# A graph network's first attention layers: two heads of one node tile per step, with the mix transposed

**Profiler page.** How to read it: one execution, slowest core, us unless ns; L and a number is a source line. 1 busy time by engine, 2 the same in 40 slices (tenths; PEclk the granted TensorE clock), 3 DMA queues, 4 the chain that set the end, 5 groups by cost and what they waited for, 6 DMA issues and landing times.

```text
span 1476.5 us, 24266 instructions
## 1 busy us (share of the span) xinstructions
PE 1391.4 (94%) x9001; PEld 1243.1 (84%) x9001; DVE 692.3 (47%) x2029; ACT 462.1 (31%) x1053; POOL 152.4 (10%) x137
## 2 busy tenths in 40 slices
PE   7998999999989999988899999899999988999997
PEld 6996786777889999878799999789998767888886
DVE  8996342423443322379742322287534236443432
ACT  4555442433413222133223233165431110111111
POOL 3000000000000000067300000054310010000000
PEclk9999999999989999976989999895559989899998
DMA  3000000000036566000055664000001000545441
GB/s 95 2 1 23 7 1 28 0 0 8 1 130 214 203 204 212 9 15 1 1 200 201 203 224 143 1 1 1 1 1 58 1 15 1 212 173 185 170 175 70
DMA packets 18587, 117.74 MB, mean 80 GB/s; under 512 B 2477, under 2 KB 3457, under 8 KB 7507
## 3 DMA queue, kind: packets, MB, share of 16 engines
q1 hardware_dynamic: 17024, 110.64, 21.4%
q0 software_dynamic: 1488, 6.08, 1.5%
HBM read 116.08 MB, written 0.64 MB: 79 GB/s over the span
## 4 chain that ended last, share of the span: by engine, by line
PE 81%; DVE 11%; issue 4%; ACT 2%; POOL 1%; DMA 1%; SPq 0%; POOLq 0%; DVEq 0%; ACTq 0%
PE PS L757 16%; PE PS L771 11%; PE PS L605 8%; PE PS L546 8%; PE PS L559 7%; PE PS L587 5%; PE PS L596 5%; PE PS L719 5%; PE PS L735 4%; PE PS L538 4%; DVE KT L1552 3%; DVE C L1219 2%; PE PS L724 2%; PE PS L637 2%; PE PS L678 1%
## 5 line engine op out<-in xcount | busy, mean ns | idle before, releaser
L757 PEld LDWEIGHTS PS<-XB,WA 128*128 128x128 f32 (+1 forms) x1904 | 228.8, 191 | 13.9 <-issue 7.7
L757 PE MATMUL PS<-XB,WA 128*128 128x128 f32 (+1 forms) x1904 | 237.7, 284 | 2.6 <-ACT XB L1018 1.3
L546 PE MATMUL PS<-ident 128*128 128x128 f32 x1304 | 197.2, 310 | 1.7 <-ACT HT L1050 1.7
L546 PEld LDWEIGHTS PS<-ident 128*128 128x128 f32 x1304 | 181.6, 221 | 3.4 <-issue 2.4
L605 PE MATMUL PS<-VS,PT 125*125 125x64 f32 (+1 forms) x1200 | 179.8, 305 | 0.0
L605 PEld LDWEIGHTS PS<-VS,PT 125*125 125x125 f32 x1200 | 179.8, 234 | 0.0
L771 PE MATMUL PS<-WB,HT 128*128 128x256 f32 x748 | 175.1, 384 | 0.0
L771 PEld LDWEIGHTS PS<-WB,HT 128*128 128x128 f32 x748 | 136.8, 190 | 21.5 <-issue 5.6
L1033 ACT ACTIVATE HT<-PS,WA 128x128 f32<-128x128 f32 x272 | 85.3, 365 | 163.3 <-PE PS L757 163.3
L596 PE MATMUL PS<-ident,C 125*125 125x125 f32 x600 | 112.2, 328 | 18.2 <-ACT PT L946 18.0
L946 ACT ACTIVATE PT<-PS 125x625 f32<-125x625 f32 x120 | 82.5, 688 | 143.4 <-PE PS L596 143.4
(11 more groups left out here) (277 smaller groups left out, 1704.7 us busy)
## 6 DMA issues: line engine op xcount, KB each, us to landing
WB<-in_l_w SPq DMA_DIRECT2D x34, 1024.0 KB
WA<-in_l_w SPq DMA_DIRECT2D x17, 1364.0 KB, 5.9
WA<-in_l_w SPq DMA_DIRECT2D x17, 1030.0 KB, 4.8
WA<-in_l_w SPq DMA_DIRECT2D x17, 1028.0 KB, 4.9
WB<-in_l_w SPq DMA_DIRECT2D x17, 640.0 KB
GQK<-in_l_wqk POOLq DMA_DIRECT2D x3, 512.0 KB, 3.9
GVS<-in_l_wvs POOLq DMA_DIRECT2D x3, 512.0 KB, 4.5
rows<-in_rows POOLq DMA_DIRECT2D x1, 1511.7 KB, 11.0
```

Source lines behind the costliest of these rows:

```text
L546: pe.matmul(bank, ident[:, :], ident[:, :], start=True, stop=True)
L757: last = pe.matmul(HB[j % 2][0:w, k * SLOTS:(k + 1) * SLOTS], WA[s][:, f * n1 + at:f * n1 + at + w], XB[:, s, f, :], start=(f == 0), stop= ...
```

**Timings so far.**

- median of 3 runs: 1479.22 us (1476.87 to 1480.15)
- profiled execution, its own time: 1478.15 us
- its span: 1476.5 us
- TensorE busy (its weight loads): 1391.4 us, 94% (1243.1 us, 84%)
- VectorE, ScalarE, GpSimd busy: 692.3 us, 462.1 us, 152.4 us
- chain that ended last, by engine: TensorE 81%, VectorE 11%, issue 4%, ScalarE 2%
- stages of the first network, us from the span's start: counting of edges to about 127, attention 148.7 to 213.7, between layers to 241.0, attention to 309.2, between layers to 336.2, attention to 401.2

**Reference program.**

```python
def _transformer_conv(x, src, dst, Wq, bq, Wk, bk, Wv, bv, Ws, bs):
    q = (x @ Wq + bq).reshape(N, H, Dh)
    k = (x @ Wk + bk).reshape(N, H, Dh)
    v = (x @ Wv + bv).reshape(N, H, Dh)
    score = jnp.einsum('ehd,ehd->eh', q[dst], k[src]) / np.sqrt(Dh)
    m = jax.ops.segment_max(score, dst, num_segments=N)
    ex = jnp.exp(score - m[dst])
    denom = jax.ops.segment_sum(ex, dst, num_segments=N)
    alpha = ex / denom[dst]
    msg = alpha[:, :, None] * v[src]
    out = jax.ops.segment_sum(msg, dst, num_segments=N)
    return out.reshape(N, H * Dh) + x @ Ws + bs

for i in range(L):                       # L = 3
    x = _transformer_conv(x, src, dst, Wq[i], bq[i], Wk[i], bk[i], Wv[i], bv[i], Ws[i], bs[i])
    if i < L - 1:
        x = jax.nn.relu(_batch_norm(x, bn_gamma[i], bn_beta[i]))   # over the nodes
```

**Modification.** Work of the first network now goes by pairs: the two heads that lie in the same 128 partitions of the queries and keys, ten pairs per layer. The scores of the two heads alternate, one reading partitions 0 to 63 and the other 64 to 127, into different PSUM banks. The query is scaled by -0.125, so that the masked operation is a minimum and its result is directly the bias of the exponential (scale -1). GpSimd divides the probabilities by their denominators before the transposes. In the mix, the values (125 x 64) are the weights and the transposed probabilities (125 columns) stream; the two heads write partitions 0 to 63 and 64 to 127 of one PSUM region, to which two matmuls with the skip weights have already written the skip product. The result is thus transposed already: ScalarE copies it with the skip bias into `ZT`, from which the statistics and the next layer's input are taken; only the last layer turns it back. The copies out of the transposes are shared between ScalarE and VectorE. The skip columns leave the value projection (256 columns in place of 512), and all four query and key projections have PSUM banks of their own. The warming matmuls inside attention are gone and 24 stay between layers. The weights of all three layers are loaded at the start, into buffers that are idle then. The loops over layers are unrolled. Around this, the first layer norm is spread over blocks of the edge counting, and the logarithms of the counts are taken tile by tile. The core of the diff (first the buffers, GpSimd, TensorE, then ScalarE, then VectorE):

```diff
+        P4 = c_space[:, 0:4 * N].rearrange("p (a n) -> p a n", a=4)
+        low = sb("low", [R, 4])
+        ZT = SG
+        bsT = sb("bsT", [P, LAYERS * KC])
...
+        spare = [WA[1], WB[1]]
+        L0QK = [GQK[:, :, :, :]] + [w[:, 0:4 * D].rearrange("p (q c d) -> p q c d", q=2, c=KC) for w in spare]
+        L0VS = [GVS[:, :, :]] + [w[:, 4 * D:8 * D].rearrange("p (c d) -> p c d", c=KC) for w in spare]
...
+        FOUR = [PS[0:R, 4 + h, 0:4 * R].rearrange("p (s n) -> p s n", n=R) for h in range(2)]
+        FIFTH = PS[0:R, 6, 0:2 * R].rearrange("p (s n) -> p s n", n=R)
+        MIXED = [PS[:, 7, c * P:c * P + R] for c in range(KC)]
+        BACK = PS[0:R, 7, D:2 * D]
+        SKIPS = PS[:, 5, D:D + LAYERS * KC]
...
             def layer_weights(i):
-                pool.dma_start(GQK[:, :, :, :], a["l0_wqk"][i]).then_inc(in_graph_w, 16)
-                pool.dma_start(GVS[:, :, :], a["l0_wvs"][i]).then_inc(in_graph_w, 16)
+                pool.dma_start(L0QK[i], a["l0_wqk"][i]).then_inc(in_l0w[i], 16)
+                pool.dma_start(L0VS[i], a["l0_wvs"][i]).then_inc(in_l0w[i], 16)
...
-            with pool.Fori(0, LAYERS - 1) as i:
-                pool.wait_ge(vs_ready, i * T + T)
-                layer_weights(i + 1)
-                power(FRS[:, :], FVE[:, :], P, bn_var, i + 1, bn_rstd)
+
+            def l0_scale(i, p):
+
+                g = 10 * i + p
+                t, c = divmod(p, KC)
+                for h in range(2):
+                    pool.wait_ge(l0_rden, 2 * g + h + 1)
+                    x = P4[:, 2 * (g % 2) + h, :]
+                    nc.gpsimd.tensor_scalar(x, x, rden[:, t, 2 * c + h:2 * c + h + 1], None, ALU.mult).then_inc(l0_scaled, 1)
+
+            for i in range(LAYERS):
+                for p in range(10):
+                    l0_scale(i, p)
+                if i < LAYERS - 1:
+                    power(FRS[:, :], FVE[:, :], P, bn_var, i + 1, bn_rstd)
...
+            def l0_queries(i):
+                if i == 0:
+                    pe.wait_ge(xt_ready, 2)
+                else:
+                    pe.wait_ge(l0_xt, 2 * i)
+                pe.wait_ge(in_l0w[i], 32)
...
+                for j, (q, m) in enumerate([(1, 0), (0, 0), (1, 1), (0, 1)]):
+                    wide(flat[:, j * 1024:(j + 1) * 1024], [L0QK[i][:, q, c, m * 128:(m + 1) * 128] for c in range(KC)],
                          [XT[:, c, :] for c in range(KC)], P, qk_ready)
+
+            def l0_values(i):
+                pe.wait_ge(qk_done, 4 * i + 4)
                 for t in range(T):
-                    if t >= 2:
-                        pe.wait_ge(vs_done, T * i + (t - 1))
+                    if t == 4:
+                        pe.wait_ge(vs_done, T * i + 1)
                     for c in range(KC):
-                        last = pe.matmul(Y[t % 2][0:R, :], XT[:, c, t * R:(t + 1) * R], GVS[:, c, :],
+                        last = pe.matmul(PS[0:R, 4 + t % 4, 0:D], XT[:, c, t * R:(t + 1) * R], L0VS[i][:, c, 0:D],
                                          start=(c == 0), stop=(c == KC - 1))
                     last.then_inc(vs_ready, 1)
-                pe.wait_ge(qk_done, 4 * i + 4)
-                pe.wait_ge(vs_done, T * i + T)
+
+            def l0_score(i, p):
+
+                g = 10 * i + p
+                t, c = divmod(p, KC)
+                if p < KC:
+                    pe.wait_ge(qk_done, 4 * i + 2 * p + 2)
+                if g >= 1:
+                    pe.wait_ge(l0_masked, 2 * g)
+                for lo, w in SPLITS:
+                    for h in range(2):
+                        r = slice(64 * h, 64 * h + 64)
+                        last = pe.matmul(H[h][0:R, lo:lo + w], QT[r, c, t * R:(t + 1) * R], KT[r, c, lo:lo + w],
+                                         start=True, stop=True)
+                        if lo > 0:
+                            last.then_inc(l0_scored, 1)
+
+            def l0_turn(i, p):
+
+                g = 10 * i + p
+                if p == 0:
+                    pe.wait_ge(vs_done, T * i + T)
+                for h in range(2):
+                    pe.wait_ge(l0_scaled, 2 * g + h + 1)
+                    if g >= 1:
+                        if h == 0:
+                            pe.wait_ge(l0_copied_a, 2 * g - 1)
+                        else:
+                            pe.wait_ge(l0_copied_v, g)
+                    for s in range(4):
+                        last = pe.transpose(FOUR[h][:, s, :], P4[:, 2 * (g % 2) + h, s * R:(s + 1) * R], ident[0:R, 0:R])
+                    last.then_inc(l0_turned, 1)
+                if g >= 1:
+                    pe.wait_ge(l0_copied_a, 2 * g)
+                for h in range(2):
+                    last = pe.transpose(FIFTH[:, h, :], P4[:, 2 * (g % 2) + h, 4 * R:5 * R], ident[0:R, 0:R])
+                last.then_inc(l0_turned, 1)
+
+            def l0_mix(i, p):
+
+                g = 10 * i + p
+                t, c = divmod(p, KC)
+                if c == 0 and i * T + t >= 1:
+                    pe.wait_ge(l0_zt, 2 * (i * T + t))
+                    if i == LAYERS - 1 and t >= 1:
+                        pe.wait_ge(l0_out, t)
+                for k in range(KC):
+                    pe.matmul(MIXED[c], L0VS[i][:, k, D + c * P:D + (c + 1) * P], XT[:, k, t * R:(t + 1) * R],
+                              start=(k == 0), stop=False, skip_group_check=True)
+                pe.wait_ge(l0_copied_a, 2 * g + 2)
+                pe.wait_ge(l0_copied_v, g + 1)
+                for s in range(T):
+                    for h in range(2):
+                        at = (2 * c + h) * 64
+                        last = pe.matmul(MIXED[c][64 * h:64 * h + 64, :], VS[:, s, at:at + 64], PT[:, h, s, :],
+                                         start=False, stop=(s == T - 1), skip_group_check=True)
+                last.then_inc(l0_mixed, 1)
...
+            def l0_turn_back(t):
+
+                pe.wait_ge(l0_zt, 2 * ((LAYERS - 1) * T + t + 1))
+                for c in range(KC):
+                    last = pe.transpose(BACK[:, c * P:(c + 1) * P], ZT[:, c, t * R:(t + 1) * R], ident[:, :])
+                last.then_inc(l0_back, 1)
...
-            keep_warm(PS[:, 7, 0:128], 4)
-            l0_project(0)
-            turn_counts()
-            with pe.Fori(0, LAYERS - 1) as i:
-                attention(20 * i, T * i, 4, 64, True)
-                turn(Z, i + 1, tile_out, T * i + T)
-                keep_warm(PS[:, 4, 256:384], 20)
-                l0_project(i + 1)
-            attention(20 * (LAYERS - 1), T * (LAYERS - 1), 4, 64, True)
+            for i in range(LAYERS):
+                l0_queries(i)
+                if i == 0:
+                    pe.wait_ge(qk_done, 2)
+                    turn_counts()
+                    l0_values(i)
+                for p in range(12):
+                    if p < 10:
+                        l0_score(i, p)
+                    if p == 0 and i > 0:
+                        l0_values(i)
+                    if p >= 2:
+                        l0_mix(i, p - 2)
+                    if 1 <= p <= 10:
+                        l0_turn(i, p - 1)
+                    if i == LAYERS - 1 and p >= 3 and p % 2 == 1:
+                        l0_turn_back(p // 2 - 1)
+                if i < LAYERS - 1:
+                    keep_warm(PS[:, 0, 0:128], 24)
...
+            def l0_exp(i, p):
+
+                g = 10 * i + p
+                t, c = divmod(p, KC)
+                for h in range(2):
+                    act.wait_ge(l0_masked, 2 * g + h + 1)
+                    k = 2 * (g % 2) + h
+                    act.activation(P4[:, k, :], P4[:, k, :], ACT.Exp, bias=low[:, k:k + 1], scale=-1.0,
+                                   accum_out=den[:, t, 2 * c + h:2 * c + h + 1]).then_inc(l0_prob, 1)
+
+            def l0_copy(i, p):
+
+                g = 10 * i + p
+                if g >= 1:
+                    act.wait_ge(l0_mixed, g)
+                act.wait_ge(l0_turned, 3 * g + 1)
+                act.activation(PT[:, 0, 0:4, :], FOUR[0], ACT.Copy).then_inc(l0_copied_a, 1)
+                act.wait_ge(l0_turned, 3 * g + 3)
+                act.activation(PT[:, :, 4, :], FIFTH, ACT.Copy).then_inc(l0_copied_a, 1)
+
+            def l0_tile(i, t):
+
+                act.wait_ge(l0_mixed, 10 * i + 2 * t + 2)
+                for c in range(KC):
+                    act.activation(ZT[:, c, t * R:(t + 1) * R], MIXED[c], ACT.Identity, bias=bsT[:, KC * i + c:KC * i + c + 1])\
+                       .then_inc(l0_zt, 1)
...
-            with act.Fori(0, LAYERS - 1) as i:
-                attention(20 * i, T * i, 4)
-                act.wait_ge(bn_affine, i + 1)
-                normal_relu(i + 1, XT, xt_ready)
...
-            attention(20 * (LAYERS - 1), T * (LAYERS - 1), 4)
+            for i in range(LAYERS):
...
+                        act.activation(CT[:, :, t * R:(t + 1) * R], H5[t % 2][0:R, 0:T, 0:R], ACT.Copy)\
+                           .then_inc(ct_copied, 1)
+                for p in range(12):
```

(194 more changed lines are left out.)

50 lines of the change are left out of this document (26 added, 24 removed).

**Outcome.** New time over old: 0.9597, so faster.

| | before | after |
|---|---|---|
| median, us | 1479.68 (1476.87 to 1483.79, 4 runs) | 1419.90 (1416.64 to 1425.14, 4 runs) |
| ratio to before | | 0.9597 (95% interval 0.9560 to 0.9634) |
| profiled execution, time / span | 1478.15 / 1476.5 us | 1425.14 / 1423.4 us |
| TensorE busy | 1391.4 us, 94% | 1337.5 us, 94% |
| GpSimd busy | 152.4 us | 264.3 us |

The kernel is 59.8 us faster. It takes the profiled run 61.4 us less to reach the router, and 8 us more from there to its end, in code that is the same. The counterparts of the earlier trace rows are in the chain of waits of the new kernel, in layer one (start us, length us, engine, tile, line, records). L702 is the scores, L737 the skip product, L744 the mix, L720 and L725 the transposes.

What follows compares the result with a forecast made beforehand. TensorE was taken to bound the stage. 41 us less in the pairs, 16 between layers and 2 at the start, against 12 for filling and draining and 2 for turning back, gave 45 less: 1436 us, range 1412 to 1462.

Steps and rivals of the forecast that it cites:

- the clock: Whole kernel: some of the 45 us gain may be lost to a lower granted clock, 0.94 between layers before.
- TensorE works on two heads at once: Pairs: scores of two row halves overlap, 1.26 us for 2.52; mix of two partition halves overlaps, 1.04 for 2.08.
- 4.7 us a pair: Steady state of the first network: a pair of heads takes 4.7 us in place of 6.08, 41 us less over 30.
- The supplement: Steady state: 4.7 us taken over TensorE's 4.2 because score to scaled probabilities is one chain across the other engines.
- the stretches between layers: Between layers, 27.3 us before: transposes back, part of the warming and half the value projection go, 16 us less in all.
- filling and draining: Start and end of each layer: the longer pipeline costs perhaps 4 us a layer, 12 in all.
- the last layer's turning back: End of the last layer: turning its transposed result back costs 2 us.
- The warming: Between layers: part of the warming goes, within the about 8 us less each time.
- The first scores: Ahead of layer one: start and logarithms may give 2 us.
- The way to a slower kernel: Pairs: neither row nor partition halves overlap, 6.5 us a pair, 13 us more over 30, about 1490 us; slower had 0.06.

**Why the prediction was right in its mechanism and too small in its sum.**

The prediction was 1436 us, with a range of 1412 to 1462; the kernel took 1419.9 us, 59.8 us less than before, where 45 had been summed up (and 2 of them given to the clock).

**The main cause: TensorE works on two heads at once.** The prediction took TensorE for the bound and expected the scores, whose two heads read different halves of the partitions, and the mix, whose two heads write different halves, to overlap. They do. Four score matmuls of two heads take 1.26 us, as long as two matmuls of one head took before, and the ten products of the mix take 1.22 us in place of 2.08. With the mix of another pair put between the two heads' scores, so that they cannot meet, the scores took 2.52 us again and the kernel 1461.3 us; with the two heads' products of the mix one after the other as well, it took 1480.2 us, a ratio of 1.0007 (0.9976 to 1.0038) to the kernel before. From the first score to the router this last kernel took 58.7 us more than the new one. TensorE's own time in the pairs makes up to 51 of them (24 x 1.26 = 30 and 30 x 0.70 = 21; with the mix alone in turn, 15.1 of the 21 showed); 6.3 are waits for ScalarE that came with the other order and are not the overlap's. So the overlaps are worth an estimated 45 to 51 of the 62.8 us that this stage gained, and the rest comes from the stretches between the layers. The Trainium skill's page "TensorEngine Tiling (Array Packing)", section "Tiling Modes", says that different tiles can load weights and multiply in parallel; the traces agree (1.26 us for four matmuls on two row halves, as for two on one).

**The first step that was mis-sized: 4.7 us a pair.** The sum of TensorE's pieces had been 4.2 us, and 0.5 was added because the way from the scores to the scaled probabilities leads over VectorE, ScalarE and GpSimd. The pair took 4.41 us, and TensorE had no gap in it. The supplement was not needed in the steady state, although GpSimd's scaling took 1.88 us and not the 1.18 assumed, because each pair's chain has two mixes, the previous pair's transposes and the next pair's scores to run in, 6.3 us of TensorE's work. The margin is small: in one pair of layer one the second scaling ended at 191.51 us, and TensorE began that pair's transposes at 191.58, with head 0's in front. The pieces themselves were 1.26 for the scores (1.26 predicted), 1.29 for the transposes (1.48), 1.22 for the mix (1.04) and 0.64 for the skip product (0.42). Over 30 pairs the gain is 50 us in place of 41.

**The second: the stretches between layers and the longer pipeline, taken together.** The stretches were forecast 16 us shorter, filling and draining 12 us longer and the last layer's turning back 2, which leaves 2 us of gain; it was 13.2. The stretches went from 27.3 and 27.0 us to 14.2 and 15.2, 24.9 less. The rows of the first one, before and after (start us, length us, engine, tile, line, records):

```profile
215.10 1.99 PE PS L531 x10
217.09 5.41 PE PS L546 x40
222.50 8.64 PE PS L538 x32
231.14 8.61 PE PS L637 x20
```

```profile
203.32 5.55 PE PS L586 x48
208.87 8.64 PE PS L578 x32
```

The value projection alone was 8.6 us, more than the 8 forecast for a whole stretch. The transposes back were 2.0, and waits on VectorE in front of the transposes and behind the values 1.4 and 1.2. The warming, part of which was to go, did not get shorter. In the second stretch ScalarE's logarithms of the counts (4.5 us) stand in the chain; without them it might have been shorter still, which was not tried.

**Filling and draining came out near its figure by luck.** The layers' time beyond ten pairs at the steady rate is 9.0, 8.4 and 10.1 us where it was 4.2, 7.4 and 4.2, so 11.7 us more, against 14 forecast with the turning back. But 9.1 of it is the halved value projection of layers two and three, which the forecast had booked with the stretches. The turning back adds 0.66 us to each of three pairs of layer three, 2.0 us as forecast. The value projection fills time in which the first pairs wait for the other engines: put before the first scores again, it made the stage over two layers 11.4 us longer. TensorE's waits in the three layers are 4.9, 2.5 and 2.8 us, 4.7 of them for GpSimd's scalings. The first scores came 1.5 us later, not 2 us earlier.

Together: 50.1 us less in the pairs, 24.9 less between the layers, 11.7 more in the layers, 1.5 more ahead of them and 0.4 more between the last mix and the router are the 61.4 us that the profiled run gained until the router.

**The clock took some back.** The profiled run needed 61.4 us less until the router, but its whole span is only 53.1 us shorter. The rest, which computes the same, took 1074.8 us at a granted clock of 0.87 where it had taken 1066.5 us at 0.89. That run was the slowest of the new kernel's four; by the medians the gain is 59.8 us. The late first scores go with the clock too: between 100 and 148 us of the span it was 0.89 where it had been 1.00, and the 32 records of layer one's query and key projections took 10.60 us, where layer two's took 8.64. In the six variants that were run it was 0.85 to 0.87 there, and their first scores came another 1.6 to 3.8 us later, with the same code up to them. Why the clock is lower there was not tested. The forecast had named a lower clock as a possibility, with no more than 2 us in the sum.

**The way to a slower kernel** that was named, neither overlap happening at 6.5 us a pair, was built and took 6.36 us a pair. Its time was not the 1490 us forecast but 1480.2: the mix kept a part of its overlap, the scores of 6 of the 30 pairs stayed together, and the stretches between the layers were shorter than forecast.

**What to carry to other kernels.**

Where TensorE is busy without a gap, with operands that fill only half of its rows or half of its columns, look for two such products that are independent and put them next to each other: here the second head's scores cost nothing, and ten products of the mix 1.22 us where one head after the other took 1.92. If a product streams 64 columns past a 125 x 125 weight, swapping the operands makes it one that fills half the columns, and so one that can be paired. Keep the rest of such a rewrite apart in the accounts: here it brings shorter stretches between layers and costs a skip product, a longer fill and 112 us of GpSimd, and these came out about even. And where a pipeline's first units wait for other engines, put work there that has to be done anyway: it takes up the wait, and it kept TensorE's clock at 2.4 GHz, which fell to 1.2 GHz for 10.2 and 6.8 us with the value projection back in its old place.

**What the hardware showed that had not been expected.**

**Row halves overlap even when their matmuls do not alternate.** With head 0's two score matmuls before head 1's two, the first record of head 1 started 13 ns after the first of head 0, ahead of head 0's remaining ones: all four records of 512 columns began before any of the 113 that stand between them in the program. A pair took 4.42 us against 4.41. The Trainium skill's page "TensorE: Matmul & The Clock Gate", section "The mechanism", says that matmuls keep the program's order in start and end; this trace shows a matmul of the other row half starting ahead of its turn, and the measurement decides. Where other work stands between the heads, the overlap is gone: with the skip product and twenty records of the mix between the two heads' scores, these took 1.26 us twice. For the column halves it is limited as well: with five products of head 0 before five of head 1 in the mix, head 1's first record started 0.70 us after head 0's first, when seven of head 0's ten records had begun, and the mix took 1.92 us in place of 1.22.

**GpSimd scales 125 x 625 numbers in 1.88 us on average here,** 1.84 at the least, where the scaling elsewhere in the kernel had taken 1.18 on average and 0.78 at the least. VectorE's work beside it is not what makes the difference: scalings during which VectorE was busy for 0.08 us and for 1.92 us both took 1.85, and 57 of the 60 lie between 1.84 and 1.88. Whether the operand in place does was not tried.

**A stretch of code that was not touched runs at another clock.** Equal lengths of time in nearly the same part of the program, 360 us that begin 480 us after the last mix of the first network, before and after:

```profile
881.20:1241.20 360.00, 337.30 (x1950) 306.31 (x1949) 166.89 (x423) 112.65 (x219) 65.48 (x49) 0.80 0.07 25
```

```profile
819.40:1179.40 360.00, 343.29 (x1878) 313.20 (x1879) 161.78 (x407) 111.51 (x217) 64.23 (x48) 0.75 0.07 24
```

0.80 and 0.75 are averages over the two levels of 2.4 and 1.2 GHz; TensorE gets through 1878 records in this time where it got through 1950. Across executions the time of one kernel goes with its clock: the new kernel took 1416.6 us at 0.908 and 1425.1 at 0.895, the kernel before 1474.2 at 0.917 and 1489.0 at 0.904. At the same clock of 0.904, the new kernel's 1419.9 us stand against 1489.0, a difference of 69 us, but between single executions that were not timed side by side. What makes TensorE's clock lower behind the first network in the new kernel was not tested.
